# Moving row sums, results and the last normalisations of a language-model tower between VectorE, ScalarE and GpSimd

## The chip, the cores and the metric

The kernel runs on all 8 cores of one Trainium2 chip. The batch of 64 sequences is split, so each core works on its own 8 sequences. The time is the device time of the slowest core in microseconds (us). Five engines of a core run side by side, each through its own queue in the order in which the program was written, and wait for each other by semaphores: TensorE (PE, with its weight loads as PEld), VectorE (DVE), ScalarE (ACT), GpSimd (POOL) and SyncE (SP), which issues the transfers.

## The reference, cut to what matters

The computation is a tower of three parts: four layers of a state-space model on embedded tokens, one attention in which keys are spread over hashed buckets, and a linear layer on values rounded to an 8-bit float.

```python
for l in range(4):                       # x: (64, 128, 256)
    xp = x @ W_in.T; x_in, x_gate = split(xp)            # 256 -> 2 * 512
    u = silu(conv4(x_in) + cb)
    hs = scan(h = 0.95 * h + 0.05 * (u @ WB.T))
    y = (hs @ WC.T + Dv * u) * silu(x_gate)
    z = y @ Wo.T + x
    x = (z - mean(z)) * rsqrt(var(z) + 1e-5) * g + b
n = layernorm(x)
Q, K, V = n @ Wq.T, n @ Wk.T, n @ Wv.T                   # 16 channels a head, 16 heads
logits = tanh(K @ planes) / scale @ protos               # 8 tables of 16 buckets
probs = softmax(logits, over the 16 buckets of a table)
bucket_K, bucket_V = probs.T @ K, probs.T @ V
attn = softmax(Q @ bucket_K.T / 4)
h = x + (attn @ bucket_V) @ Wo.T + bo
x_q = float8_e4m3fn(clip(layernorm(h) / input_scale, -448, 448))
out = h + (x_q * input_scale) @ (weight_fp8 * weight_scale).T + bias
```

## The kernel before, in words

**The tower.** The tower is worked off in 16 steps (4 layers by 4 groups of two sequences, `STEPS` is 16 here; step STEPS-1 is the last). PE projects, DVE convolves (`tap`), scans and sums (`y_sum`, `y_gate`), ACT makes the activations and the rounded high parts, POOL the low parts (`split_u`, `split_y`). The end of a step is the normalisation of z: `z_stats` and `z_variance` (DVE), `z_scale` (POOL, the power -0.5) and `z_norm` (DVE, L950), which subtracts the mean and scales. For the last layer `z_norm` writes to xt, and POOL's `gains` multiplies and adds the layer's gain and shift.

**The attention.** For each of the 8 sequences b: PE `logits(b)`; DVE `most_logits(b, 0..3)` (L1039), the maxima of each table; PE `turn_logit_maxima` and `lower_logits` (subtract them); ACT `exp_logits(b, 0..3)` (L756); DVE `total(b, 0..1)` (L1046), the sums of the 16 exponentials of every bucket table, one instruction for half of the heads; DVE `total_reciprocal(b, 0..1)` (L1055); POOL `share(b, 0..3)` (L506), exponentials times reciprocals. Then PE `buckets(b)` (L1474), `scores(b)` (L1489), DVE `most_scores(b, 0..3)` (L1064), PE `turned_scores`, `lower_scores`, ACT `exp_scores`, PE `heads(b)` (L1547), DVE `heads_reciprocal(b)` (L1073) and `heads(b)` (L1080), PE `project(b)` (L1559). Three buffers `e` hold the exponentials of three sequences: emb, e_own and gate_all in the profile.

**The 8-bit layer.** For each b: DVE `residual_sum` (L1090, h), `sum_stats`, `sum_moments`, `sum_variance`; POOL `sum_scale` (L511) and `add_bias` (L519, hb); DVE `input_gain` (L1111), `input_shift` (L1116); ACT `scaled` (L799, v); DVE `clip`, `binade`, `step_size` (L1122, L1127, L1133) and `step_up`, `step_down` (L1139, L1146), which round to 8 bits; PE `turn_input` (L1568), ACT `take_input` (L807), PE `fp8_layer` (L1579), DVE `result` (L1154), and SP sends the result out.

**The order.** From the end of the tower on, every engine's order is written out by hand as a list of calls at the end of its block, and the lists interleave the 8 sequences. The eight banks of PSUM are handed on by a table, `tenants`: each bank has a list of what lives in it one after the other, and PE waits until the last reader of the tenant before is done (`await_vacant`). The kernel holds no planner of its own: table and lists stand there as they are.

## Time and profile before

| | |
|---|---|
| median of 3 runs | 332.13 us (331.74 to 333.1) |
| the profiled execution's own time | 334.14 us |
| its span, slowest core (core 1) | 332.3 us |
| spans of the 8 cores | 328.9 to 332.3 us |
| mean granted clock of the cores | 0.975 to 0.981 |
| busy, of the span | PE 304.8 us (92%), DVE 294.5 us (89%), ACT 231.4 us (70%), POOL 221.9 us (67%) |

The span runs from the first to the last instruction of a core; the profiled execution's own time is 1.8 us longer than the span of its slowest core, and 2.0 us longer than the median. All stretches below are given in microseconds from the span's start, on core 1. The steps of the tower take the time up to about 200 us, the attention and the 8-bit layer the rest. Durations of single instructions are means of a group where a group is shown, and a row of the timeline holds one instruction or a few merged ones (x2, x3), whose times overlap a little. The idle time in brackets is the engine's own, just before the row, with what ended it.

### The profile page before, as it was taken

Reading aid. Unit: us, or ns where it says so; the run is one execution under the profiler, and the core shown is the slowest. Engines: PE = TensorE matmul, PEld = TensorE weight load, DVE = VectorE, ACT = ScalarE, POOL = GpSimd, SP = SyncE. Lnnn points to the kernel's source line nnn. Section 1 sums busy time; section 2 is a strip of 40 time slices with the busy share of each in tenths; the row PEclk is TensorE's granted clock in tenths of the full one; section 3 lists DMA queues with packets and bytes.
Section 4 is the critical chain, followed back from the end, with each engine's and each line's share of the span. In section 5 each row is a group of like instructions: output and inputs, shape, how many; then the busy total and the mean of one; then the engine's idle time right before and its main releaser. Section 6 shows DMA issues by size and latency. Waiting matters only on the chain.

```text
span 332.3 us, 9821 instructions; the slowest of 8 cores (328.9 to 332.3 us)
## 1 busy us (share of the span) xinstructions
PE 304.8 (92%) x3756; PEld 282.8 (85%) x3756; DVE 294.5 (89%) x691; ACT 231.4 (70%) x462; POOL 221.9 (67%) x202
## 2 busy tenths in 40 slices
PE   5769999999999999999999889999999998897953
PEld 5669999999999999999999789678787885696842
DVE  2378998998999999999999988799878999999794
ACT  2379997798889878988887955885756485461711
POOL 7656899988886879886888988777530642551230
PEclk9769999999999999999999999999999999999995
DMA  5854601301220011010000000000000000000001
GB/s 115 195 144 82 172 16 49 112 25 40 65 82 29 6 63 65 2 34 34 32 2 1 2 0 2 3 4 2 2 4 2 2 22 2 16 22 2 4 33 48
DMA packets 8382, 12.75 MB, mean 38 GB/s; under 512 B 1552, under 2 KB 4752, under 8 KB 8336
## 3 DMA queue, kind: packets, MB, share of 16 engines
q1 hardware_dynamic: 7952, 11.08, 12.1%
q0 software_dynamic: 384, 1.05, 1.3%
q8 instruction: 30, 0.49, 0.6%
q14 instruction: 16, 0.13, 0.1%
HBM read 11.07 MB, written 1.05 MB: 36 GB/s over the span
## 4 chain that ended last, share of the span: by engine, by line
PE 68%; DVE 13%; issue 12%; ACT 3%; another core or an unknown queue 1%; POOL 1%; POOLq 0%; DVEq 0%; ACTq 0%
PE bank L1238 29%; PE bank L1299 13%; PE bank L1254 4%; PE bank L1272 2%; PE bank L1270 2%; PE bank L1287 2%; PE bank L1440 2%; PE bank L1322 2%; PE bank L1458 2%; PE bank L1474 2%; PE bank L1585 1%; PE bank L1489 1%; DVE nmx L1064 1%; DVE u_all L963 1%; DVE lmax L1039 1%
## 5 line engine op out<-in xcount | busy, mean ns | idle before, releaser
L963 DVE SCALAR_TENSOR_TENSOR u_all<-bank,par,u_all 128x254 f32<-128x254 f32 (+2 forms) x192 | 77.5, 466 | 8.3 <-ACT u_all L626 7.4
L1238 PE MATMUL bank<-xh,win_h 128*128 128x256 f32 x288 | 60.9, 294 | 5.0 <-DVE u_all L963 3.5
L1238 PE MATMUL bank<-xl,win_h 128*128 128x256 f32 x288 | 58.0, 284 | 0.0
L1238 PE MATMUL bank<-xh,win_l 128*128 128x256 f32 x288 | 57.9, 283 | 0.0
L1238 PEld LDWEIGHTS bank<-xh,win_h 128*128 128x128 f32 x288 | 45.1, 195 | 6.6 <-issue 6.3
L429 POOL TENSOR_TENSOR ul_all<-u_all,uh_all 128x512 fp32r<-128x512 f32 x32 | 41.3, 1294 | 8.0 <-ACT u_all L645 7.8
L1238 PEld LDWEIGHTS bank<-xh,win_l 128*128 128x128 f32 x288 | 45.2, 194 | 0.0
L1238 PEld LDWEIGHTS bank<-xl,win_h 128*128 128x128 f32 x288 | 44.9, 193 | 0.1
L435 POOL TENSOR_TENSOR yl<-u_all,yh 128x512 fp32r<-128x512 f32 x32 | 41.1, 1293 | 2.0 <-ACT yh L568 1.8
L1299 PE MATMUL bank<-wo_h,yh 128*128 128x256 f32 x128 | 36.0, 281 | 0.0
L1299 PE MATMUL bank<-wo_l,yh 128*128 128x256 f32 x128 | 35.7, 279 | 0.0
L1299 PE MATMUL bank<-wo_h,yl 128*128 128x256 f32 x128 | 35.7, 279 | 0.0
L626 ACT ACTIVATE u_all<-bank,par 128x256 f32<-128x256 f32 x64 | 32.4, 558 | 3.8 <-remote 3.5
L904 DVE SCALAR_TENSOR_TENSOR bank<-u_all,par,bank 128x256 f32<-128x256 f32 x64 | 28.9, 478 | 1.7 <-PE bank L1272 1.7
L568 ACT ACTIVATE yh<-u_all 128x512 fp32r<-128x512 f32 x32 | 20.1, 630 | 13.8 <-DVE u_all L913 10.1
L423 POOL TENSOR_TENSOR xl<-x_res,xh 128x512 fp32r<-128x512 f32 x15 | 19.5, 1300 | 12.5 <-ACT xh L560 12.4
L644 ACT ACTIVATE uh_all<-u_all 128x512 fp32r<-128x512 f32 x32 | 20.0, 626 | 9.2 <-DVE u_all L963 9.2
L1299 PEld LDWEIGHTS bank<-wo_h,yh 128*128 128x128 f32 x128 | 24.1, 188 | 0.0
L1299 PEld LDWEIGHTS bank<-wo_h,yl 128*128 128x128 f32 x128 | 24.0, 188 | 0.0
L1299 PEld LDWEIGHTS bank<-wo_l,yh 128*128 128x128 f32 x128 | 24.0, 188 | 0.0
L913 DVE TENSOR_TENSOR u_all<-bank,gate_all 128x512 f32<-128x512 f32 x32 | 21.8, 682 | 0.4
L506 POOL TENSOR_TENSOR e_own<-e_own,lrec 128x512 f32<-128x512 f32 x12 | 12.5, 1071 | 14.0 <-DVE lrec L1055 14.0
(185 smaller groups left out, 852.3 us busy)
## 6 DMA issues: line engine op xcount, KB each, us to landing
win_raw<-in_win SPq DMA_DIRECT2D x7, 512.0 KB
wo_raw<-in_wo SPq DMA_DIRECT2D x4, 512.0 KB, 4.8
wc_raw<-in_wc SPq DMA_DIRECT2D x8, 128.0 KB
out<-zn SPq DMA_DIRECT2D x8, 128.0 KB, 1.7
win_raw<-in_win SPq DMA_DIRECT2D x2, 256.0 KB
wb_raw<-in_wb SPq DMA_DIRECT2D x4, 128.0 KB
win_raw<-in_wqk SPq DMA_DIRECT2D x1, 512.0 KB
win_raw<-in_wv SPq DMA_DIRECT2D x1, 256.0 KB
```

What stands on the lines that cost most here:

```text
L423: nc.gpsimd.tensor_tensor(xl[s % XB][:], x_res[:, :, tokens(s)], xh[s % XB][:].bitcast(F32), ALU.subtract).then_inc(x_low, 1)
L429: nc.gpsimd.tensor_tensor(ul[s % 2][:, c], u[s % UB][:, c], uh[s % 2][:, c].bitcast(F32), ALU.subtract).then_inc(u_low, 1)
L435: nc.gpsimd.tensor_tensor(yl[:, c], u[s % UB][:, c], yh[:, c].bitcast(F32), ALU.subtract).then_inc(y_low, 1)
L568: nc.scalar.activation(yh[:, c], u[s % UB][:, c], ACT.Copy).then_inc(y_high, 1)
L626: last = nc.scalar.activation(u[i % UB][:, m], xin[p][:, m % 2], ACT.Identity, bias=par[:, k_par, 16 + m:17 + m], scale=par[:, k_par, 4 * ...
L644: nc.scalar.activation(uh[i % 2][:, c], u[i % UB][:, c], ACT.Silu)
L904: nc.vector.scalar_tensor_tensor(hc[p][:, m % 2], u[s % UB][:, m], par[:, s // G, 20 + m:21 + m], hc[p][:, m % 2], ALU.mult, ALU.add).then ...
L913: nc.vector.tensor_tensor(u[s % UB][:, c], hc[p], gate[s % 2][:, c], ALU.mult).then_inc(y_full, 1)
L963: nc.vector.scalar_tensor_tensor(dst[:, :, n:T], src[:, :, 0:T - n], par[:, k_par, 4 * m + 3 - n:4 * m + 4 - n], dst[:, :, n:T], ALU.mult, ...
L1238: last = nc.tensor.matmul(outp, l(k), r(k), start=(n == 0), stop=(n == 3 * chunks - 1))
L1254: last = nc.tensor.matmul(bu, wb_hl[s // G % 2][:, m, :], x[s % 2][:, m, :], start=(m + n == 0), stop=(m == MC - 1 and n == 1))
L1299: last = nc.tensor.matmul(z_of(s)[:, j, :], a[:, m, j * T:(j + 1) * T], w[b_][:, m, :], start=False, stop=(m == MC - 1 and n == 2), skip_g ...
```

## The change

**Row sums.** For the last five sequences (b from 3, `HALVED`) POOL first adds the upper 8 of a table's 16 exponentials to the lower 8 (`half_totals`, two instructions a sequence, 128x512 results in the new tile lpair), and DVE's `total` reduces 512 elements a partition instead of 1024. `total` now waits for POOL instead of for ACT.

**Results.** For the first six sequences (`ADDED`) ACT takes the 8-bit layer's product out of PSUM with its scale (`take_fp8`), and POOL adds hb (`result`, new on POOL). DVE keeps `result` for the last two. The results are written over xt, one place a sequence, so that no result waits for a transfer that has sent an earlier one.

**Last steps' rows.** In the last three steps (`SHIFTED`) ACT does `z_norm`, as scale times z plus shift; DVE makes that shift with one small instruction (`z_shift`).

**Last reciprocal.** For the last sequence PE's `heads` writes its two halves into two banks (heads and heads_late), and DVE takes reciprocal and product of each half by itself. For the last two sequences DVE makes v itself (`input_shift` is then a subtraction and a product on 128x256 in place of the 128x1 shift), and ACT's `scaled` is left out.

**Order.** The bank table and the order lists of all engines are rewritten from the tower's last step on. yh and yl move to another place in memory.

The diff, cut: of the tables only a line or two are kept.

```diff
@@ constants
+    SHIFTED = 3
+    ADDED = 6
+    HALVED = 3
+    LAST_HEADS = ("heads", "heads_late")
+    LAST = 2
@@ tiles
+        lpair = sb("lpair", [P, 2, HQ // 2, W, R // 2])
-        res = [zn[:, i] for i in range(2)]
+        res = [xt[:, b, :] for b in range(SEQS)]
@@ the banks' tenants, two of some 110 lines of the table
-                ("ts", 5, 0), ("heads", 4), ("scores", 7, 2), ("bt", 7), ("heads", 7), ("qv", 7),
...
+                ("scores", 6, 3), ("scores", 7, 0), ("ts", 7, 0), ("heads_late", 7), ("f", 4), ("qv", 7),
@@ SyncE
-                    sp.wait_ge(res_in, b + 1)
-                    sp.dma_start(out[b:b + 1, :, :].rearrange("b t d -> t (b d)"), res[b % 2]).then_inc(out_sent[b % 2], 16)
+                    sp.wait_ge(*((res_in, b + 1) if b < ADDED else (res_late, b - ADDED + 1)))
+                    sp.dma_start(out[b:b + 1, :, :].rearrange("b t d -> t (b d)"), res[b]).then_inc(out_sent[b % 2], 16)
@@ GpSimd
+                def half_totals(b, half):
+
+
+                    c = slice(2 * half, 2 * half + 2)
+                    pool.wait_ge(e_in, HQ * b + 2 * half + 2)
+                    pool.wait_ge(z_done, STEPS)
+                    if b > HALVED:
+                        pool.wait_ge(lsum_in, 2 * (b - 1) + half + 1)
+                    ev = e[b % ER][:, c, :].rearrange("p c (a r) -> p c a r", r=R)
+                    nc.gpsimd.tensor_tensor(lpair[:, half], ev[:, :, :, 0:R // 2], ev[:, :, :, R // 2:R], ALU.add
+                                            ).then_inc(lpair_in, 1)
+
...
+                def result(b):
+
+                    pool.wait_ge(f_taken, b + 1)
+                    pool.wait_ge(hb_in, b + 1)
+                    nc.gpsimd.tensor_tensor(res[b], res[b], hb[b % 3][:], ALU.add).then_inc(res_in, 1)
 
                 add_pos_late(4), split_x(1), add_pos_late(5), split_u(0, 0), add_pos_late(6), split_u(0, 1)
...
-                add_bias(1), sum_scale(1), share(4, 2), share(4, 3), add_bias(2), share(5, 0), share(5, 1)
+                share(4, 2), half_totals(5, 0), half_totals(5, 1), sum_scale(2), add_bias(2), share(4, 3)
@@ ScalarE
+                def z_norm(s, k):
+
+                    act.wait_ge(z_shifted, s - (STEPS - SHIFTED) + 1)
+                    nc.scalar.activation(xt[:, TS * (s - TURNED) + k, :], z_of(s)[:, k, :], ACT.Identity,
+                                         bias=zshift[:, k:k + 1], scale=zrstd[:, k:k + 1]).then_inc(z_normed, 1)
...
+                def take_fp8(b):
+
+                    act.wait_ge(f_in, b + 1)
+                    act.wait_ge(h_in, b + 1)
+                    act.wait_ge(scales, 4)
+                    nc.scalar.activation(res[b], bank_of("f", b)[:, 0:D], ACT.Copy, scale=scal[:, 5:6]).then_inc(f_taken, 1)
@@ VectorE
+                def z_shift(s):
+
+                    dve.wait_ge(z_rstd, s + 1)
+                    nc.vector.scalar_tensor_tensor(zshift[:], zmv[:, :, 0], -1.0, zrstd[:], ALU.mult, ALU.mult
+                                                   ).then_inc(z_shifted, 1)
 
...
-                    dve.wait_ge(e_in, HQ * b + 2 * half + 2)
-                    nc.vector.tensor_reduce(lsum[:, b % 2, c, :], e[b % ER][:, c, :].rearrange("p c (a r) -> p c a r", r=R),
-                                            AX.X, ALU.add).then_inc(lsum_in, 1)
+                    if b >= HALVED:
+                        dve.wait_ge(lpair_in, 2 * (b - HALVED) + half + 1)
+                        terms = lpair[:, half]
+                    else:
+                        dve.wait_ge(e_in, HQ * b + 2 * half + 2)
+                        terms = e[b % ER][:, c, :].rearrange("p c (a r) -> p c a r", r=R)
+                    nc.vector.tensor_reduce(lsum[:, b % 2, c, :], terms, AX.X, ALU.add).then_inc(lsum_in, 1)
...
 
                 def heads_reciprocal(b):
 
-                    dve.wait_ge(heads_in, b + 1)
                     if b:
                         dve.wait_ge(o_in, b)
-                    nc.vector.reciprocal(orec, bank_of("heads", b)[:, D:2 * D]).then_inc(orec_in, 1)
+                    if b == SEQS - 1:
+
+                        for k in range(KC):
+                            dve.wait_ge((heads_half, heads_in)[k], (1, b + 1)[k])
+                            nc.vector.reciprocal(orec[:, k * T:(k + 1) * T], bank_of(LAST_HEADS[k], b)[:, D + k * T:D + (k + 1) * T]
+                                                 ).then_inc(orec_in, 1)
+                    else:
+                        dve.wait_ge(heads_in, b + 1)
+                        nc.vector.reciprocal(orec, bank_of("heads", b)[:, D:2 * D]).then_inc(orec_in, 1)
 
                 def heads(b):
 
-                    dve.wait_ge(orec_in, b + 1)
                     if b >= 2:
                         dve.wait_ge(y_in, b - 1)
+                    if b == SEQS - 1:
+                        for k in range(KC):
+                            dve.wait_ge(orec_in, b + k + 1)
+                            c = slice(k * T, (k + 1) * T)
+                            nc.vector.tensor_tensor(o[b % 2][:, k, :], bank_of(LAST_HEADS[k], b)[:, c], orec[:, c], ALU.mult
+                                                    ).then_inc(o_in, 1)
+                        return
+                    dve.wait_ge(orec_in, b + 1)
                     nc.vector.tensor_tensor(o[b % 2][:].rearrange("p k t -> p (k t)"), bank_of("heads", b)[:, 0:D], orec,
                                                   ALU.mult).then_inc(o_in, 1)
...
                 def input_shift(b):
 
                     dve.wait_ge(gain2_in, b + 1)
+                    if b >= SEQS - LAST:
+
+                        dve.wait_ge(quant, b - 1)
+                        nc.vector.tensor_scalar(v[b % 2], h[b % 3][:], mv2[:, b, 0:1], gain2[:, b:b + 1], ALU.subtract,
+                                                ALU.mult).then_inc(v_late, 1)
+                        return
                     nc.vector.scalar_tensor_tensor(shift2[:, b:b + 1], mv2[:, b, 0:1], -1.0, gain2[:, b:b + 1], ALU.mult,
                                                    ALU.mult).then_inc(shift2_in, 1)
 
                 def clip(b):
 
-                    dve.wait_ge(v_in, b + 1)
+                    if b >= SEQS - LAST:
+                        dve.wait_ge(v_late, b + 1 - SEQS + LAST)
+                    else:
+                        dve.wait_ge(v_in, b + 1)
@@ result, VectorE
-                    if b >= 2:
-                        dve.wait_ge(out_sent[b % 2], 16 * (b // 2))
-                    nc.vector.scalar_tensor_tensor(res[b % 2], bank_of("f", b)[:, 0:D], scal[:, 5:6], hb[b % 3][:], ALU.mult,
-                                                         ALU.add).then_inc(res_in, 1)
+                    nc.vector.scalar_tensor_tensor(res[b], bank_of("f", b)[:, 0:D], scal[:, 5:6], hb[b % 3][:], ALU.mult,
+                                                   ALU.add).then_inc(res_late, 1)
@@ TensorE, heads and project
                     pe.wait_ge(es_in, HQ * b + HQ)
                     pe.wait_ge(bv_taken, b + 1)
                     pe.wait_ge(zeroed, 5)
+                    split = b == SEQS - 1
                     bank = bank_of("heads", b)
                     for k in range(KC):
+                        if split and k:
+
+                            await_vacant(pe, "heads_late", b)
+                            bank = bank_of("heads_late", b)
                         for first, part in ((0, lambda c, j: bv[:, b % 2, c, j, :]),
                                             (D, lambda c, j: count_ones[:, c // 2, :])):
                             for r in range(2):
                                 for j in range(HQ):
                                     last = nc.tensor.matmul(
                                         bank[j * W:(j + 1) * W, first + k * T:first + (k + 1) * T], part(c, j),
-                                        et[b % 2][:, j, c, :], start=(first + c == 0), stop=(first > 0 and c == 3),
-                                        skip_group_check=True)
+                                        et[b % 2][:, j, c, :], start=(first + r == 0 and (split or k == 0)),
+                                        stop=(first > 0 and r == 1 and (split or k == 1)), skip_group_check=True)
+                        if split and k == 0:
+                            last.then_inc(heads_half, 1)
                     last.then_inc(heads_in, 1)
 
                 def project(b):
                     pe.wait_ge(o_in, b + 1)
                     pe.wait_ge(raw_loaded["o"], 16 * (LAYERS + 1))
                     for k in range(KC):
+                        if b == SEQS - 1 and k:
+                            pe.wait_ge(o_in, b + k + 1)
                         last = nc.tensor.matmul(bank_of("y", b)[:, 0:D], o[b % 2][:, k, :], awo[:, k, :], start=(k == 0),
                                                 stop=(k == KC - 1))
```

What moves where, at the three places that matter. First ScalarE's queue where the tower ends and the attention begins (nt are the rows of the first layer norm, kt the keys, emb the first sequence's exponentials, xt the tower's output). Before:

```order
L691 ACTIVATE xh<-bank 128x512
L747 ACTIVATE lmax_t<-bank 128x128
L700 ACTIVATE kt<-bank 128x512
L756 ACT_TABLE_LOAD
L756 ACTIVATE emb<-bank 128x512 x3
L678 ACTIVATE nt<-xt,shift_n,rstd 128x256
L756 ACTIVATE emb<-bank 128x512
```

The same place now:

```order
L705 ACTIVATE xt<-bank,zrs 128x256 x2
L732 ACTIVATE xh<-bank 128x512
L788 ACTIVATE lmax_t<-bank 128x128
L741 ACTIVATE kt<-bank 128x512
L705 ACTIVATE xt<-bank,zrs 128x256 x2
L797 ACT_TABLE_LOAD
L797 ACTIVATE emb<-bank 128x512 x3
L719 ACTIVATE nt<-xt,shift_n,rstd 128x256 x2
L797 ACTIVATE emb<-bank 128x512
```

Two pairs of `z_norm` (L705) have come in, the second of them between the keys and the table load that stands ahead of the first exponential.

Second VectorE's queue from sequence 3's gain to the score maxima of sequence 6 (lsum<-e_own is the row sum of sequence 7, nmx the score maxima, the u_all rows the 8-bit rounding of sequence 3). Before:

```order
L1111 TENSOR_TENSOR gain2<-rstd2,scal 128x1
L1046 TENSOR_REDUCE lsum<-e_own 128x64
L1116 SCALAR_TENSOR_TENSOR shift2<-mv2,gain2 128x1
L1055 RECIPROCAL lrec<-lsum 128x64 x2
L1122 TENSOR_SCALAR u_all<-u_all 128x256
L1127 TENSOR_SCALAR u_all<-u_all 128x256
L1133 TENSOR_SCALAR u_all<-u_all 128x256
L1064 TENSOR_REDUCE nmx<-bank6 128x4
```

Now:

```order
L1185 TENSOR_TENSOR gain2<-rstd2,scal 128x1
L1196 SCALAR_TENSOR_TENSOR shift2<-mv2,gain2 128x1
L1115 RECIPROCAL lrec<-lsum 128x64
L1107 TENSOR_REDUCE lsum<-lpair 128x64
L1205 TENSOR_SCALAR u_all<-u_all 128x256
L1210 TENSOR_SCALAR u_all<-u_all 128x256
L1216 TENSOR_SCALAR u_all<-u_all 128x256
L1222 TENSOR_TENSOR u_all<-u_all 128x256
L1115 RECIPROCAL lrec<-lsum 128x64
L1229 TENSOR_TENSOR u_all<-u_all 128x256
L1124 TENSOR_REDUCE nmx<-bank6 128x4
```

The sums read lpair, the second reciprocal comes only after four of the five rounding steps, and both additions of the rounding (L1222, L1229) now stand ahead of the maxima.

Third TensorE's queue at the last heads (x_res holds the last sequence's exponentials, u_all the rounded input that is turned, wo_raw<-o is `project`). Before, from the end of heads(6):

```order
L1568 MATMUL bank<-ident,u_all 128x128 x2
L1547 MATMUL bank<-x_res,bv 32x128 x8
L1547 MATMUL bank<-x_res,count_ones 32x128 x8
L1547 MATMUL bank<-x_res,bv 32x128 x8
L1547 MATMUL bank<-x_res,count_ones 32x128 x8
L1568 MATMUL bank<-ident,u_all 128x128 x2
L1559 MATMUL bank<-wo_raw,o 128x256 x2
```

Now:

```order
L1632 MATMUL bank<-x_res,bv 32x128 x8
L1632 MATMUL bank<-x_res,count_ones 32x128 x8
L1632 MATMUL bank<-x_res,bv 32x128 x8
L1632 MATMUL bank<-x_res,count_ones 32x128 x8
L1648 MATMUL bank<-wo_raw,o 128x256 x2
L1657 MATMUL bank<-ident,u_all 128x128 x4
L1648 MATMUL bank<-wo_raw,o 128x256 x2
```

Heads(7) follows heads(6) directly, and the two turned inputs stand behind project(6).

## Rows read from the trace of the kernel before

**Rows 1.** Stretches: us; PE, PEld, DVE, ACT, POOL busy (instructions); clock; DMA share; GB/s.

```profile
193.50:215.60 22.10, 21.43 (x217) 18.86 (x217) 18.52 (x49) 13.78 (x26) 17.63 (x16) 1.00 0.01 2
215.60:258.50 42.90, 41.74 (x818) 34.10 (x818) 38.87 (x66) 28.53 (x62) 19.92 (x21) 1.00 0.01 3
258.50:313.00 54.50, 48.82 (x1084) 40.94 (x1088) 52.76 (x108) 29.00 (x68) 22.84 (x26) 1.00 0.03 10
313.00:332.30 19.30, 10.79 (x138) 8.44 (x130) 13.63 (x36) 4.31 (x10) 2.56 (x4) 0.83 0.10 36
```

**Rows 2.** The chain that ended last; start us, us, what.

```profile
255.74 1.01 DVE lsum L1046
```

**Rows 3.** Timeline of VectorE: the tower's last z_norm; start us, us, what.

```profile
210.14 0.99 DVE L950 TENSOR_SCALAR xt<-bank,zmv,zrstd 128x256 f32<-128x256 f32 x2
```

**Rows 4.** ScalarE's group of 128x256 by form, 200 to 333; busy us, mean ns.

```profile
L678 ACT ACTIVATE nt<-xt,shift_n,rstd 128x256 f32<-128x256 f32 x6 | 3.4, 608 | 0.0
```

**Rows 5.** Timeline of ScalarE around the table load.

```profile
210.10 1.28 ACT L756 ACT_TABLE_LOAD   x1
211.39 1.58 ACT L756 ACTIVATE emb<-bank 128x512 f32<-128x512 f32 x3
```

**Rows 6.** Timeline of TensorE there: the logits of sequence 1.

```profile
212.20 1.17 PE L1440 MATMUL bank<-protos,th 32*128 32x128 f32 x32
```

**Rows 7.** VectorE's groups by form, 200 to 333; busy us, mean ns, idle before.

```profile
L1046 DVE TENSOR_REDUCE lsum<-e_own 128x64 f32<-128x1024 f32 x6 | 7.1, 1202 | 0.9 <-ACT e_own L756 0.9
...
L1154 DVE SCALAR_TENSOR_TENSOR zn<-bank,scal,hb 128x256 f32<-128x256 f32 x8 | 3.7, 471 | 2.5 <-PE bank L1579 2.5
...
L1127 DVE TENSOR_SCALAR u_all<-u_all 128x256 uint32<-128x256 uint32 x8 | 3.0, 380 | 0.1
L1133 DVE TENSOR_SCALAR u_all<-u_all 128x256 f32<-128x256 f32 x8 | 3.0, 375 | 0.1
L1111 DVE TENSOR_TENSOR gain<-rstd,scal 128x1 f32<-128x1 f32 x8 | 2.9, 366 | 1.4 <-POOL rstd L511 1.3
L1122 DVE TENSOR_SCALAR u_all<-u_all 128x256 f32<-128x256 f32 x8 | 2.8, 356 | 0.1
...
L1116 DVE SCALAR_TENSOR_TENSOR shift<-mv,gain 128x1 f32<-128x1 f32 x8 | 1.8, 227 | 0.0
```

**Rows 8.** Timeline of VectorE from the last logit maxima to the score maxima.

```profile
280.34 2.48 DVE L1039 TENSOR_REDUCE lmax<-bank 128x32 f32<-128x512 f32 x4
...
286.25 2.41 DVE L1064 TENSOR_REDUCE nmx<-bank 128x4 f32<-128x512 f32 x4
```

**Rows 9.** GpSimd's groups by form, 200 to 333.

```profile
L506 POOL TENSOR_TENSOR e_own<-e_own,lrec 128x512 f32<-128x512 f32 x12 | 12.5, 1071 | 14.0 <-DVE lrec L1055 14.0
...
L519 POOL TENSOR_TENSOR hb<-h,bias 128x256 f32<-128x256 f32 x8 | 5.8, 726 | 16.3 <-DVE h L1090 16.3
...
L444 POOL TENSOR_TENSOR xt<-xt,gain 128x512 f32<-128x512 f32 x2 | 2.6, 1298 | 0.3 <-DVE xt L950 0.3
```

**Rows 10.** Timeline of TensorE there: scores(4).

```profile
284.70 1.17 PE L1489 MATMUL bank<-bkt,qm 32*128 32x128 f32 x32
```

**Rows 11.** Timeline of VectorE at the end: the last reciprocal, the last rounding.

```profile
316.84 1.76 DVE L1073 RECIPROCAL u_all<-bank 128x256 f32<-128x256 f32 x1
...
326.19 0.42 DVE L1146 TENSOR_TENSOR u_all<-u_all 128x256 f32<-128x256 f32 x1
```

**Rows 12.** Timeline of VectorE: short instructions alone and beside GpSimd.

```profile
248.49 0.16 DVE L1111 TENSOR_TENSOR gain<-rstd,scal 128x1 f32<-128x1 f32 x1 [0.67 <-POOL rstd L511]
...
274.01 0.98 DVE L1111 TENSOR_TENSOR gain<-rstd,scal 128x1 f32<-128x1 f32 x1
...
295.67 0.95 DVE L1122 TENSOR_SCALAR u_all<-u_all 128x256 f32<-128x256 f32 x1
```

**Rows 13.** Timeline of GpSimd beside them.

```profile
273.92 2.07 POOL L506 TENSOR_TENSOR gate_all<-gate_all,lrec 128x512 f32<-128x512 f32 x2
...
295.41 4.26 POOL L506 TENSOR_TENSOR e_own<-e_own,lrec 128x512 f32<-128x512 f32 x4 [2.30 <-DVE lrec L1055]
```

264 lines of the change are left out of this document (145 added, 119 removed), and 14 rows, old and new, of the table tenants.

## The prediction

> **What bounds the kernel now.** I read the busy times by stretch first [rows 1], because an average over the span hides that the bound changes. From 193.5 to 215.6 us and from 215.6 to 258.5 us TensorE is busy 21.4 of 22.1 us and 41.7 of 42.9 us: it is the bound, and VectorE has 3.6 and 4.0 us to spare. From 258.5 to 313.0 us it is the other way round: VectorE is busy 52.8 of 54.5 us, TensorE 48.8. GpSimd has 31.7 us free there, ScalarE 25.5. The chain that ended last says the same: it runs over TensorE until a row sum of sequence 4 on VectorE [rows 2], and from there mostly over VectorE. So what is taken off VectorE is worth nothing before about 255 us, nearly its own length behind it, but only while TensorE keeps up: TensorE's slack in the second stretch is 5.7 us in all. The last 19 us are a chain of dependent steps with VectorE in most of them.
>
> **Last steps' rows (cost).** The change takes six `z_norm` rows off VectorE, which cost 0.99 us a pair [rows 3], and puts them on ScalarE at 0.61 us each [rows 4], overlapping to some 1.1 us a pair. All three pairs stand where TensorE is the bound, so VectorE's 3.0 us buy nothing. The third pair is the one that hurts. Today ScalarE takes the keys, loads the exponential's table from 210.10 to 211.38, and the first exponential follows at once [rows 5]; TensorE's logits of sequence 1 at 212.20 [rows 6] wait for it, since a bank of theirs held logits(0, 0), and still does in the new table. The new order puts the last step's two rows between the keys and the load. They can't start before the place of VectorE's own pair today, 210.14 [rows 3], since they need the same scale and one more short instruction. So the load starts at about 210.2 + 1.1 = 211.3 instead of 210.10, and TensorE, which is the bound, comes 1.2 us late. Bounds: nothing if the load is hidden after all, 2.0 us if the new short shift instruction is also held up (below). I take **+1.2 us**.
>
> **Row sums up to sequence 4 (nothing).** Sequence 3's two reduces get shorter, but lie in TensorE's stretch, where VectorE's slack of 4.0 us covers also the wait for GpSimd's additions. A wait of 1.3 us more stands ahead of sequence 4's first sum, behind which the score maxima of sequence 3 are queued; they wait for TensorE until about 258.5 anyhow. In turn the second sum of sequence 4 moves behind that point, so 0.6 us of VectorE's work comes into its own stretch. Lost cover would cost up to 1.3 us.
>
> **Row sums of sequences 5 to 7 (gain).** A sum over 128x1024 takes 1.20 us [rows 7]. The trace has none over 512 from SBUF; the nearest row is the maxima over 128x512 from PSUM, four in 2.48 us, 0.62 us each [rows 8]. I take 0.56 us less a sum (1.20 less the 0.62 and a little; bounds 0.50 and 0.60, half of the whole), six times: 3.4 us. The other side is GpSimd: two 128x512 additions a sequence, between 1.07 us (a product with a repeated operand) and 1.30 us (two full operands, the nearest) [rows 9], so 2.6 us each for four sequences, 10.4 us in all, into 31.7 us of free time.
>
> **Results (gain).** `result` costs 0.47 us on VectorE [rows 7]; with overlap about 0.43. Three of the six moved (0 to 2) lie in VectorE's stretch, 1.3 us; three (3 to 5) in the last 19 us between rounding steps, another 1.3 us. ScalarE and GpSimd take them at about 0.6 and 0.73 us [rows 4, 9], beside other work. The place of its own for each result is worth nothing: no wait for a transfer shows on VectorE.
>
> **What of this is not kept.** Two places in VectorE's stretch are filled exactly by what is taken away. From the end of the last logit maxima (280.34 + 2.48 = 282.8) to the score maxima of sequence 4 at 286.25 [rows 8] VectorE does sums, reciprocals and a result; TensorE needs until 284.70 + 1.17 [rows 10] for the scores, of which 3.1 us lie behind the maxima. VectorE's filling shrinks from 3.5 to about 2.1 us, so it then waits 1.0 us. Between the maxima of sequences 6 and 7 there is a similar place worth 0.4 us. So 1.4 us are given back. The stretch gives 3.4 + 1.3 - 0.6 - 1.4 = **-2.7 us**.
>
> **The end (gain).** The last reciprocal takes 1.76 us, from 316.84 [rows 11]. Halved, its first half can start before TensorE's second half is through: 0.9 us less. Heads(7) no longer waits behind a turned input (0.4 us), and v of the last two sequences is made on VectorE in about 0.3 us instead of a shift, a hop to ScalarE and back; VectorE is full there, so that hop was mostly covered and I count 0.1. With the results: 1.3 + 0.9 + 0.4 + 0.1 = **-2.7 us**. What follows the last rounding step (326.19) is not shortened: the last turned input is no longer behind a product, but its own product is.
>
> **VectorE beside GpSimd (cost).** The same 128x1 gain takes 0.16 us alone and 0.98 us where GpSimd's share started 0.09 us earlier; a rounding step of 128x256 takes 0.95 us beside four back-to-back shares [rows 12, 13] and ends where one of them ends. The groups tell the whole price: the gains and shifts average 0.37 and 0.23 us, where one alone takes 0.15; the three kinds of rounding steps average 0.36 to 0.38 [rows 7], where I estimate 0.28 for one left alone (that is what is left for seven of the eight if one took about 1.0 us as in [rows 12]). Over eight instructions each this is 1.7 + 0.6 + 0.7 + 0.8 + 0.7, some 4.5 us of hold-ups, while GpSimd was busy 22.8 + 2.6 us [rows 1]. The change adds there eight additions of 1.30 and six of 0.73 us, 14.8 us. In proportion that is +2.6 us; the new order puts two rounding steps of sequence 3 where GpSimd has only two shares to run, so I take **+1.7 us**. Bounds: 0, if the new instructions fall beside maxima and reciprocals, which aren't slowed, and +7 us, if each of the 14 holds one short instruction for half a microsecond.
>
> The Trainium skill (SBUF — State Buffer, "Who interferes with whom") says that a VectorE instruction with two inputs in SBUF, and one in a two-port mode such as `tensor_scalar`, locks GpSimd out or is locked out for a whole instruction, while `tensor_reduce` never is. The rows agree for gain and rounding. By that rule the 16 additions of the rounding, none of which met GpSimd in this trace, are exposed too, and the sum would lean to the upper bound.
>
> **The sum** against the profiled execution's own time: 334.14 + 1.2 - 2.7 - 2.7 + 1.7 = 331.6 us; its span would be 332.3 - 2.5 = 329.8 us. The median of the runs shown is 2.0 us below the profiled one, so I say 332.13 - 2.5 = **329.6 us**.
>
> **Rivals.** *All of the relief is kept* (chance 0.25). The order lists are new from one end to the other; if the rounding steps fill the two waits (+1.4 us back), the table load doesn't reach TensorE (+1.2), and contention stays as it is (+1.7), the sum is 332.13 - 6.8 = 325.3 us; with one or two of the three, 327 to 328. For it: VectorE has nearly no idle time for 50 us, so any work taken is work saved. Against it: TensorE's slack is 5.7 us, and the load's place is in the order lists.
>
> *TensorE takes over at once* (0.20). It is busy 90% of VectorE's stretch already [rows 1]. If its waits don't shrink when VectorE is faster, because buckets(b) now waits for shares that stand behind added GpSimd work (share(4, 3) stands behind two half sums, a scale and a bias), the stretch gives 0.7 instead of 2.7: 331.6 us, within 0.5% of before. A halved reduce that costs as much as a whole one would end here too.
>
> *GpSimd holds VectorE up* (0.13), the slower side. The mechanism is that of [rows 12, 13], the place the rounding of sequences 3 to 7 and the short gains, and above all the last ten microseconds, where GpSimd now adds three results and a bias between the last rounding steps. It decides from +4.2 us of added hold-ups (then the whole change is worth nothing); at the upper bound of 7 the time is 329.6 + 5.3 = 334.9 us.
>
> **How the numbers follow.** Forecast 0.42 (328.2 to 331.0 us), all kept 0.25 (325.0 to 328.2), TensorE 0.20 (331.0 to 333.0), GpSimd 0.13 (from 333.0). About 0.5%, 1.66 us, is what a measurement can tell from no change, so faster means under 330.5 us and slower over 333.8. Faster: 0.25 and 0.36 of the forecast's 0.42, 0.61. Same: 0.20 and the other 0.06, 0.26. Slower 0.13. The range leaves out GpSimd's case and a little below the first rival: 325.0 to 333.0 us.
>
> **What the profile after would show.** The table load starting 1 us or more later than the keys' end, and logits of sequence 1 as late against the keys; sums from lpair at 0.62 to 0.68 us; VectorE waiting about 1 us for TensorE ahead of sequence 4's score maxima; gains and rounding steps beside GpSimd's additions at 0.7 to 1.3 us; a reciprocal of 128x128 at 0.9 us. I am wrong if the span moved up to 258 us (then the load or the tower's end weighs otherwise), or if short instructions beside GpSimd cost no more in total than the 4.5 us of before.

## The result, and the profile after

The changed kernel takes 339.42 us (median of 6 runs) against 332.31 in the same series: ratio 1.0204, interval 1.0173 to 1.0235. It is slower by about 2% (the interval lies on both sides of 2% and wholly above 1), where 329.6 us was predicted; the range (325.0 to 333.0) misses it too. One of the six runs took 364.41 us, with four cores at a lower clock than the others, and is left out of the ratio. The profiled execution has a span of 337.8 us on core 4.

Busy time by stretch, the stretches cut at the same events as in [rows 1]; same columns:

```profile
195.40:218.80 23.40, 20.59 (x209) 17.64 (x208) 17.64 (x44) 15.43 (x30) 16.21 (x15) 1.00 0.01 2
218.80:262.20 43.40, 41.58 (x819) 34.07 (x820) 36.52 (x66) 28.46 (x63) 25.35 (x26) 1.00 0.01 3
262.20:318.10 55.90, 49.55 (x1092) 40.69 (x1094) 52.39 (x107) 30.03 (x72) 32.59 (x35) 1.00 0.03 10
318.10:337.80 19.70, 10.67 (x130) 8.42 (x122) 13.94 (x33) 4.25 (x11) 4.97 (x7) 0.76 0.11 35
```

The first stretch is 1.3 us longer. In the third VectorE was to lose 4 us of work; it lost 0.4 (52.76 to 52.39), and the stretch grew by 1.4. (On the other cores the third stretch is longer still, as core 4 is the one whose clock didn't fall there; see below.) GpSimd got 9.8 us more. VectorE's groups of the whole stretch from 203 us (busy us, mean ns, idle before), against [rows 7]:

```profile
L1107 DVE TENSOR_REDUCE lsum<-lpair 128x64 f32<-128x512 f32 x10 | 6.6, 661 | 5.9 <-POOL lpair L524 5.9
L1222 DVE TENSOR_TENSOR u_all<-u_all 128x256 f32<-128x256 f32 x8 | 4.6, 580 | 0.1
L1205 DVE TENSOR_SCALAR u_all<-u_all 128x256 f32<-128x256 f32 x8 | 4.1, 508 | 0.0
L1210 DVE TENSOR_SCALAR u_all<-u_all 128x256 uint32<-128x256 uint32 x8 | 3.7, 461 | 0.1
...
L1136 DVE RECIPROCAL u_all<-bank 128x128 f32<-128x128 f32 x2 | 1.8, 922 | 0.0
```

The short sums took 0.66 us each, as foreseen, but VectorE stood 5.9 us waiting for them. Both waits stand ahead of the first sums of sequences 3 and 4; those of 5 to 7 waited for no addition:

```profile
241.72 0.69 DVE L1107 TENSOR_REDUCE lsum<-lpair 128x64 f32<-128x512 f32 x1 [3.79 <-POOL lpair L524]
...
260.73 0.69 DVE L1107 TENSOR_REDUCE lsum<-lpair 128x64 f32<-128x512 f32 x1 [2.07 <-POOL lpair L524]
```

`step_up` (L1222), `clip` (L1205) and `binade` (L1210) got dearer: before, they took 3.4, 2.8 and 3.0 us. The row of `step_up` before:

```profile
L1139 DVE TENSOR_TENSOR u_all<-u_all 128x256 f32<-128x256 f32 x8 | 3.4, 420 | 0.1
```

Where did 7 us go? To answer that, every kernel below is compared with before by the positions of five events. A position is the start of the event, counted from a mark: ScalarE's load of the temperature's table (at 183.62 us on the core of the page before, 184.13 after). The table gives the median over the eight cores, minus the same of before. The median of the mark itself lies at 180.1 to 181.8 us, without a pattern by kernel, and is taken for noise of the tower. Behind the mark, kernels with the same code agree within about 0.1 us. Differences in us at: the exponent's table load (at 26.4 us behind the mark in before), the logit maxima of 5 (78.7), the exponents of 7 (101.4), the last reciprocal (133.3), the last rounding (142.7):

| kernel | load | maxima 5 | exp. 7 | recip. | rounding | ratio to before |
|---|---|---|---|---|---|---|
| the change | +2.8 | +3.1 | +6.0 | +5.1 | +6.4 | 1.0204 (1.0173-1.0235) |
| rows_on_dve | +0.9 | +1.1 | +4.1 | +3.2 | +4.4 | 1.011 (1.002-1.020) |
| sums_on_dve | +2.8 | +3.4 | +7.6 | +6.4 | +7.7 | 1.0205 (1.012-1.029) |
| results_on_dve | +2.8 | +3.2 | +6.1 | +4.6 | +6.3 | 1.0158 (1.007-1.025) |
| three_undone | +0.9 | +1.5 | +5.8 | +5.3 | +7.0 | 1.0175 (1.006-1.029) |
| maxima_first | +2.8 | +3.5 | +4.0 | +3.1 | +4.4 | 1.0109 (1.004-1.018) |
| repaired | +0.7 | +1.6 | +1.7 | +0.8 | +2.0 | 1.0051 (1.003-1.007) |
| last_rows_behind | +1.4 | +3.0 | +5.8 | +4.9 | +6.2 | 1.0226 (1.019-1.026) |
| shift_clear | +3.4 | +4.1 | +6.8 | +5.9 | +7.1 | 1.0214 (1.018-1.025) |
| three_results_back | +2.8 | +3.1 | +6.0 | +5.1 | +6.4 | 1.0224 (1.018-1.027) |
| old_lists_tail | -0.1 | -0.1 | 0.0 | -0.2 | +0.1 | 1.0033 (1.001-1.006) |
| old_lists_sums | -0.1 | +1.3 | +5.1 | +3.7 | +3.6 | 1.0155 (1.010-1.021) |
| old_lists_moves | 0.0 | +1.4 | +5.7 | +4.4 | +6.1 | 1.0213 (1.016-1.027) |
| late_sums | -0.1 | -0.2 | +0.4 | 0.0 | 0.0 | 1.0021 (1.000-1.004) |
| late_sums_results | 0.0 | -0.1 | +1.7 | +1.5 | +1.8 | 1.006 (1.004-1.008) |
| delayed_maxima | 0.0 | +0.1 | +3.0 | +2.7 | +2.7 | 1.0067 (1.004-1.009) |

So the change lost 2.8 us in the head, 2.9 between the maxima of 5 and the exponents of 7, got 0.9 back, and lost 1.2 at the end (6.36 less 5.13). Behind the last rounding it gained 0.6 (5.7 instead of 6.2 us to the end). That is 5.8 us of the 7.1; the rest lies ahead of the mark or between the median and the slowest core, and isn't divided here.

### The profile page after: what moved, and what is told of

Same layout as the page of the kernel before. It is cut to its first block, busy times and chain, and to the rows that moved or that the text cites. A ratio compares the mean times of both kernels' runs of the same rounds, so it can differ in the third digit from the quotient of the medians.

```text
span 337.8 us, 9853 instructions; the slowest of 8 cores (334.7 to 337.8 us)
## 1 busy us (share of the span) xinstructions
PE 307.3 (91%) x3756; PEld 284.0 (84%) x3756; DVE 292.8 (87%) x684; ACT 235.4 (70%) x472; POOL 239.2 (71%) x218
## 3 DMA queue, kind: packets, MB, share of 16 engines
q0 software_dynamic: 384, 1.05, 1.3%
HBM read 11.07 MB, written 1.05 MB: 36 GB/s over the span
## 4 chain that ended last, share of the span: by engine, by line
PE 57%; DVE 19%; issue 9%; POOL 5%; ACT 5%; DMA 4%; DVEq 0%; ACTq 0%; POOLq 0%; SPq 0%
PE bank L1318 26%; PE bank L1379 11%; PE bank L1334 4%; DVE lmax L1095 4%; PE bank L1350 2%; PE bank L1352 2%; DVE u_all L1140 2%; DMA wb_raw<-in_wb 2%; PE bank L1367 2%; DVE nmx L1124 2%; PE bank L1402 2%; DVE lsum L1107 2%; DMA emb<-in_tok_emb,idx 2%; PE bank L1632 2%; POOL emb L532 1%
## 5 line engine op out<-in xcount | busy, mean ns | idle before, releaser
L435 POOL TENSOR_TENSOR xl<-x_res,xh 128x512 fp32r<-128x512 f32 x15 | 19.5, 1299 | 12.6 <-ACT xh L595 12.5
L1095 DVE TENSOR_REDUCE lmax<-bank 128x32 f32<-128x512 f32 x32 | 20.3, 679 | 1.2 <-PE bank L1520 1.1
```

The source lines that it names most:

```text
L435: nc.gpsimd.tensor_tensor(xl[s % XB][:], x_res[:, :, tokens(s)], xh[s % XB][:].bitcast(F32), ALU.subtract).then_inc(x_low, 1)
L1095: nc.vector.tensor_reduce(lmax[:, b % 2, q, :], bank_of("logits", b, q)[:].rearrange("p (a r) -> p a r", r=R), AX.X, ALU.max, negate=True) ...
```

## Experiments: what each move is worth

**rows_on_dve**, in VectorE's list (the first pair behind `scale_protos()`), and in ScalarE's, for k = 1, 2, 3:

```
- z_shift(STEPS - k)
+ z_norm(STEPS - k, 0), z_norm(STEPS - k, 1)
...
- z_norm(STEPS - k, 0), z_norm(STEPS - k, 1)
```

> The changed kernel with the last three steps' rows back on VectorE, all else as changed. Held-shift theory (the 128x2 shift, right behind GpSimd's power, meets GpSimd's next addition, and ScalarE's last pair stands ahead of the exponent table): exp_logits(0) starts 3 to 3.5 us earlier, the kernel takes 335.5 to 336.5 us (ratio to before 1.010 to 1.013). Rival, the lists and the moved yh and yl cost the 3.5 us: within 1 us of the changed kernel, 338.5 to 339.5 us.

The ratio came (1.011), but the exponents of 0 start 1.9 us earlier and not 3 to 3.5: 1.9 of the head's 2.8 us are the rows' move. The 0.9 left come with what else is new there, the lists and the bank table. The cause I gave for the 1.9 is not borne out, below.

**sums_on_dve**, **results_on_dve** (with the results at before's places in VectorE's list), and **three_undone**, which has both and rows_on_dve:

```
- HALVED = 3
+ HALVED = 8
...
- ADDED = 6
+ ADDED = 0
```

> The changed kernel without GpSimd's ten half sums; VectorE sums 1024 numbers for every sequence. Contention theory (the additions on GpSimd hold VectorE's short instructions up between 268 and 282 us, and delay the shares of sequence 4): the 3.3 us lost from the logit maxima of 5 to those of 7 are back, less 2 us of longer sums: 337 to 338 us. Rival, VectorE's order lost them: the longer sums add to it, 340 to 342 us.

> The changed kernel with all eight results on VectorE. If the six results moved are worth what the prediction took (0.4 to 0.5 us each in the middle, 1.3 us at the end), 341 to 342 us. If their GpSimd and ScalarE parts delay as much as they relieve, 339 to 339.8 us.

> All three moves undone; what is left of the change: the lists of all engines, the bank table, the halved last reciprocal, the last two rows v on VectorE. If the losses are the three moves': 330 to 331.5 us (the end's 1 to 2 us gained). If the lists lose: 333 us or more.

The contention theory of the first one fell: without GpSimd's additions the stretch from maxima 5 to exponents 7 is 1.3 us longer, not shorter. (That is by the positions; the ratios, 1.0205 and 1.0204, don't tell the two apart. TensorE's clock fell on all eight cores there, so a part of the 1.3 may be its.) The results are worth nothing either way (6.3 against 6.4 at the last rounding). With all three undone the kernel is still 7.0 us late there. What is left then is mostly the order and the bank table, so I looked for what VectorE does ahead of the logit maxima of 6.

**maxima_first**: VectorE's list only:

```
- most_logits(6, 0), most_logits(6, 1), clip(2), most_logits(6, 2), binade(2)
- most_logits(6, 3), step_size(2), heads_reciprocal(3), step_up(2), heads(3), step_down(2)
+ most_logits(6, 0), most_logits(6, 1), most_logits(6, 2), most_logits(6, 3)
+ heads_reciprocal(3), clip(2), heads(3), binade(2), step_size(2), step_up(2), step_down(2)
...
- binade(1), total_reciprocal(4, 1)
...
+ most_scores(3, 3), total_reciprocal(4, 1)
```

> The changed kernel with VectorE's list of before at two places: total_reciprocal(4,1) ahead of the logit maxima of 5, and clip(2), binade(2), step_size(2) behind the maxima of 6 and not between them. In the kernel with all three moves undone the stretch from the maxima of 5 to those of 7 was still 4.3 us longer than before, so the order is the suspect. Order theory: 2 to 3 us of that stretch come back, 336.5 to 337.5 us at a time before of 332.3 (ratio 1.012 to 1.016). Contention theory: GpSimd's half sums lost them, nothing changes (ratio 1.020).

2.4 us of the stretch's 2.9 came back; as the earlier reciprocal puts the maxima of 5 back by 0.4, 2.0 are left at the exponents of 7. Timeline of VectorE in the changed kernel (start us, us, what): two rounding steps stand between the maxima, and both are held up by GpSimd's four shares of 5:

```profile
277.88 1.27 DVE L1095 TENSOR_REDUCE lmax<-bank 128x32 f32<-128x512 f32 x2
279.07 1.05 DVE L1205 TENSOR_SCALAR u_all<-u_all 128x256 f32<-128x256 f32 x1
280.04 0.68 DVE L1095 TENSOR_REDUCE lmax<-bank 128x32 f32<-128x512 f32 x1
280.64 0.54 DVE L1210 TENSOR_SCALAR u_all<-u_all 128x256 uint32<-128x256 uint32 x1
281.11 0.68 DVE L1095 TENSOR_REDUCE lmax<-bank 128x32 f32<-128x512 f32 x1
```

```profile
277.89 4.20 POOL L532 TENSOR_TENSOR gate_all<-gate_all,lrec 128x512 f32<-128x512 f32 x4
```

In maxima_first the four maxima are one row:

```profile
276.83 2.47 DVE L1095 TENSOR_REDUCE lmax<-bank 128x32 f32<-128x512 f32 x4
```

**TensorE's clock.** TensorE waits for these maxima. Its timeline on core 3 of the changed kernel, then its stretches there (columns of [rows 1]):

```profile
277.83 0.44 PE L1657 MATMUL bank<-ident,u_all 128*128 128x128 f32 x2 [1.29 <-ACT qm L762]
279.96 0.30 PE L1529 MATMUL bank<-ident,lmax 128*128 128x128 f32 x1 [1.70 <-DVE lmax L1095]
280.20 1.38 PE L1554 MATMUL bank<-e_own,win_raw 128*32 128x128 f32 x32
281.51 2.09 PE L1538 MATMUL bank<-spread,lmax_t 32*128 32x512 f32 x8
```

```profile
266.00:276.50 10.50, 10.46 (x198) 8.47 (x197) 10.43 (x20) 6.76 (x14) 7.36 (x8) 1.00 0.05 16
276.50:280.00 3.50, 0.52 (x7) 0.27 (x3) 3.50 (x7) 1.27 (x3) 3.50 (x4) 1.00 0.00 0
280.00:283.00 3.00, 3.00 (x41) 1.79 (x45) 2.88 (x5) 1.15 (x3) 0.13 (x1) 0.64 0.01 3
283.00:287.00 4.00, 4.00 (x77) 3.19 (x74) 2.06 (x4) 2.94 (x8) 2.17 (x2) 0.84 0.02 4
```

On core 4, whose clock stayed up, behind the same wait:

```profile
281.93 0.30 PE L1529 MATMUL bank<-ident,lmax 128*128 128x128 f32 x1 [1.70 <-DVE lmax L1095]
282.16 1.08 PE L1554 MATMUL bank<-e_own,win_raw 128*32 128x128 f32 x32
```

The same place in before:

```profile
276.75 0.30 PE L1449 MATMUL bank<-ident,lmax 128*128 128x128 f32 x1 [1.50 <-DVE lmax L1039]
276.99 1.08 PE L1474 MATMUL bank<-e_own,win_raw 128*32 128x128 f32 x32
278.00 1.14 PE L1458 MATMUL bank<-spread,lmax_t 32*128 32x512 f32 x8
```

In the 3.5 us from 276.5 TensorE is busy for 0.52. Then the granted clock is 0.64 on average, so part of the stretch is at 1.2 GHz and not 2.4, and eight matrix instructions take 2.09 us and not 1.14. This happened on seven of the eight cores. On them the stretch from maxima 5 to exponents 7 took 25.4 to 25.5 us (one 26.7), on core 4, with the same waits, 24.6; before has 22.6 to 22.8 and maxima_first 23.1 on every core. So the clock costs 0.9 us (2.1 on the one), and two rounding steps and a late reciprocal 1.5. The other 0.5 is still there in maxima_first. The Trainium skill (TensorE: Matmul & The Clock Gate, Part 1) says that the clock follows how busy the array has lately been, 1.2 GHz when idle and 2.4 GHz when busy. Core 3's rows agree: 0.64 on average behind 3.5 us with 0.52 busy, 0.84 in the 4 us after that. Why core 4 kept its clock they don't show.

**delayed_maxima**, on before, tests it without any other part of the change:

```
 def most_logits(b, q):
+    for extra in range(3 if (b, q) == (6, 0) else 0):
+        nc.vector.tensor_reduce(spare[:, extra, :], <the same maxima>)
```

> Before with three more reductions of 0.6 us on VectorE ahead of the logit maxima of 6, into a tile of their own: a pure delay of 1.8 us. In the changed kernel TensorE stood still for 3.5 us there with one instruction between, and its next instructions took twice as long. Clock theory: the idle time here becomes 3.5 us too, the matrix instructions behind it take 0.12 us and not 0.06, and the delay costs more than itself, 2.5 to 4 us. Rival, a delay costs what it is: 1.8 us or less.

Timeline of TensorE:

```profile
275.30 0.45 PE L1453 MATMUL bank<-ident,lmax 128*128 128x128 f32 x1 [3.07 <-DVE lmax L1043]
275.67 1.94 PE L1478 MATMUL bank<-e_own,win_raw 128*32 128x128 f32 x32
277.54 2.09 PE L1462 MATMUL bank<-spread,lmax_t 32*128 32x512 f32 x8
```

The wait is 3.07 us, where 3.5 was expected. The delay of 1.8 us put the end of the maxima back by 1.6, and the exponents of 7 by 3.0. On the slowest core, whose rows these are, the granted clock is 0.50 over the 3 us from 275.0. One core waited as long (3.02 us) and kept its clock at 1.00, and there the stretch is only 1.6 us longer than before. So a delay at this place costs more than itself, and the core whose clock stayed up shows that the clock makes the difference.

## Experiments: the moves in the old order

The three **old_lists** kernels have the changed kernel's functions with the lists and bank table of before. In _tail, heads(7) and the last reciprocal are in halves and v is late; _sums has only the half sums (for 7 ahead of `add_bias(3)`); _moves has both and the six results.

```
- ("ts", 7, 2), ("f", 4)
+ ("ts", 7, 2), ("heads_late", 7), ("f", 4)
...
- scaled(6), scaled(7), take_input(6)
+ take_input(6)
...
- share(b, 0)
+ half_totals(b, 0), half_totals(b, 1), share(b, 0)
```

> Before's lists with the changed end alone: heads(7) and its reciprocal in halves, the last two rows v on VectorE; results, sums and rows as before. Prediction's terms for these: 0.9 and 0.1 us gained: ratio 0.996 to 0.998. If the halves of the reciprocal only move the wait: 1.000.

> Before's lists with GpSimd's half sums for 3 to 7 alone. Taking them out of the changed kernel cost 1.3 us: if the same holds here, ratio 0.995 to 0.997. If the list of before leaves them no room on GpSimd (the shares of 5 behind 2.5 us of additions), 1.000 to 1.004.

> Before's lists and banks with the half sums, the six results and the changed end, the rows kept on VectorE. If the new lists and the rows on ScalarE are the loss: 0.990 to 0.996 of before. If the moves themselves lose: 1.002 or more.

**_tail** moves no event behind the mark by more than 0.2 us: no gain of 0.9. VectorE had hardly waited for heads(7) before (0.12 us), so the first half starts 0.2 us earlier, and two halves take 1.84 us and not 1.76. (The runs' 0.3% is not in these events; what it is stays open.) **_sums**, the half sums alone, lose 3.6 us at the last rounding, far more than either reading of the expectation had. Timeline of VectorE:

```profile
237.33 0.69 DVE L1102 TENSOR_REDUCE lsum<-lpair 128x64 f32<-128x512 f32 x1 [3.41 <-POOL lpair L524]
...
257.23 0.69 DVE L1102 TENSOR_REDUCE lsum<-lpair 128x64 f32<-128x512 f32 x1 [2.12 <-POOL lpair L524]
...
272.39 0.69 DVE L1102 TENSOR_REDUCE lsum<-lpair 128x64 f32<-128x512 f32 x1 [2.06 <-POOL lpair L524]
```

A half sum spares VectorE 0.54 us and puts a 1.27 us addition, and whatever GpSimd has queued ahead of it, between the exponent and the sum. At 5 that was the bias of 2, which waits for VectorE itself. TensorE's wait for the maxima of 6 became 3.1 us and the clock fell on seven cores.

**_moves** is as late at the last rounding as the changed kernel (6.1 against 6.4 us), though it has before's lists and banks and the rows on VectorE. So the second reading came: in before's order too the moves lose, at the places given to them there, and the new lists can't be the whole cause.

**late_sums**: on the old lists, half sums for 5 to 7 only.

```
+ HALVED = 5
...
- share(4, 3), add_bias(2)
+ share(4, 3), half_totals(5, 0), half_totals(5, 1), add_bias(2)
```

> Before's lists with half sums for 5, 6 and 7 alone, those of 5 ahead of add_bias(2) on GpSimd. With them behind it VectorE had waited 2.06 us for the first one of 5, and 3.4 and 2.2 us at 3 and 4. Queue theory (an addition pays only where VectorE reaches the sum after GpSimd has finished): these waits are gone, 1 to 3 us gained, ratio 0.991 to 0.998. Contention theory (two engines reading and writing the same memory): the loss stays, 1.003 or more.

The wait is gone:

```profile
268.13 0.67 DVE L1102 TENSOR_REDUCE lsum<-lpair 128x64 f32<-128x512 f32 x1
269.55 0.64 DVE L1102 TENSOR_REDUCE lsum<-lpair 128x64 f32<-128x512 f32 x1
```

So the queue made the loss between the maxima of 5 and the exponents of 7 (3.8 us there in _sums, 0.6 here). The run also takes out the half sums of 3 and 4, and with them the 1.4 us ahead of the maxima of 5. But 3.2 us less of reduces are worth nothing either: the other events are where they were, the exponents of 7 are 0.4 us later, the ratio is 1.002.

**late_sums_results**: late_sums with results 0 to 2 moved, on GpSimd where it is idle; for the first:

```
- take_queries(2, 1)
+ take_queries(2, 1), take_fp8(0)
...
- share(5, 3)
+ share(5, 3), result(0)
```

> Before with half sums of 5 to 7 and results 0 to 2 on ScalarE and GpSimd, each at a place where GpSimd is idle. If VectorE is still what the middle waits for, 1.4 us less of its work is worth 0.5 to 1.5 us: ratio 0.996 to 0.999 of before. If the middle now hangs on TensorE and ScalarE in turn: 1.001 to 1.003, like the half sums alone.

Slower than either reading, by the clock. TensorE's wait is 0.4 us longer than before's 1.50: the maxima of 6 end 0.3 us later, as they do in late_sums (0.4), and TensorE is ready for them 0.1 us earlier, where in late_sums it was 0.25 later. On six of eight cores the clock fell behind it:

```profile
276.71 0.45 PE L1525 MATMUL bank<-ident,lmax 128*128 128x128 f32 x1 [1.93 <-DVE lmax L1090]
277.09 1.94 PE L1550 MATMUL bank<-e_own,win_raw 128*32 128x128 f32 x32
```

Those six need 24.4 to 24.5 us for the stretch, the other two, with waits of 1.89 and 1.93, need 23.2.

## Experiments: the head and the end

Timelines of VectorE and GpSimd in the changed kernel's head: the shift of 128x2, usually 0.15 us, is held up by GpSimd's addition that started just ahead of it.

```profile
192.37 1.12 DVE L997 SCALAR_TENSOR_TENSOR zrs<-zmv,zrs 128x2 f32<-128x2 f32 x1
...
205.93 1.23 DVE L997 SCALAR_TENSOR_TENSOR zrs<-zmv,zrs 128x2 f32<-128x2 f32 x1
...
212.10 0.15 DVE L997 SCALAR_TENSOR_TENSOR zrs<-zmv,zrs 128x2 f32<-128x2 f32 x1
```

```profile
192.20 1.28 POOL L512 TENSOR_TENSOR xt<-xt,bo 128x512 f32<-128x512 f32 x1
...
205.85 1.29 POOL L512 TENSOR_TENSOR xt<-xt,bo 128x512 f32<-128x512 f32 x1
```

ScalarE (the last pair, the load):

```profile
212.29 1.02 ACT L705 ACTIVATE xt<-bank,zrs 128x256 f32<-128x256 f32 x2 [0.35 <-DVE zrs L997]
213.33 1.28 ACT L797 ACT_TABLE_LOAD   x1
```

**last_rows_behind**, and below the line of dots **shift_clear** (and its first shift moved behind `states(STEPS - 1)`):

```
- z_norm(STEPS - 1, 0), z_norm(STEPS - 1, 1), exp_logits(0, 0), exp_logits(0, 1)
+ exp_logits(0, 0), exp_logits(0, 1), z_norm(STEPS - 1, 0), z_norm(STEPS - 1, 1)
...
- z_shift(STEPS - 2), most_logits(0, 1), most_logits(0, 2)
+ most_logits(0, 1), most_logits(0, 2), z_shift(STEPS - 2)
- z_norm(STEPS - 2, 0), z_norm(STEPS - 2, 1), norm_high(1)
+ norm_high(1), z_norm(STEPS - 2, 0), z_norm(STEPS - 2, 1)
```

> The changed kernel with the last step's two rows on ScalarE behind the second exponent instead of ahead of the table load. If their place ahead of the load costs the 1.9 us of the head: the load 1 to 1.5 us earlier, 337.5 to 338.5 us. If the earlier rows and the held shift cost it: nothing changes.

> The changed kernel, rows on ScalarE, with each 128x2 shift moved to where GpSimd is idle and norm_high(1) ahead of the second pair of rows. If the two held shifts (1.12 and 1.25 us where 0.14 is usual) are half of the head's 1.9 us: logits(1) start 0.6 to 1 us earlier. If the pair of rows of the last step (1.13 us on ScalarE, which TensorE waits for at logits(1)) is all of it: nothing changes.

Neither came as expected. **last_rows_behind**: the load is 1.4 us earlier, but TensorE's logits of 1 start 0.1 us later, the exponents of 1 are only 0.5 earlier, those of 2 only 0.2. The bank table says why: `("logits", 1, 2)` is the first in a bank that holds the last step's z until its rows are read (`z_normed`), and `("logits", 1, 1)` follows `("logits", 0, 0)`, whose exponent must be made. Before, VectorE read the rows; now ScalarE does both, one behind the other at either place.

**shift_clear**: VectorE spends 0.64 and 0.34 us on the shifts instead of 1.12 and 1.23, but both now stand later in its list, the rows wait for the shift, and what stands behind them waits for the rows. The load and the logits of 1 start 0.6 us later, and TensorE now waits 2.6 us ahead of these logits instead of 1.4. Behind that its clock fell on seven of eight cores (0.57 to 0.65 over the next 4 us), and on the slowest one the logits took 1.74 us and not 1.17:

```profile
213.22 1.74 PE L1520 MATMUL bank<-protos,th 32*128 32x128 f32 x32 [2.58 <-ACT emb L797]
```

On the core whose clock stayed at 1.00 the exponents of 1 are 0.6 us later than in the changed kernel, on the others 1.1 to 1.2. So what the held-up shifts cost is not shown: the run cleared them only by moving them back. The head's 1.9 us come with the rows on ScalarE (rows_on_dve). That they are the longer chain of shift and rows ahead of the banks, with the last pair's 1.0 us in it, is argued from the bank table and not shown by a run.

**three_results_back**, with results 3 to 5 at before's places in VectorE's list:

```
- ADDED = 6
+ ADDED = 3
```

> The changed kernel with results 3 to 5 back on VectorE. Hold-up theory for the end (VectorE's shift, gain, step_up, clip of the last two rows stood beside GpSimd's results and bias sums at 0.47 to 0.94 us each where before had 0.15 to 0.43): from sum_variance(7) to step_down(7) 1 us less, in all 0.5 to 1 us faster than the changed kernel. The prediction's term (results 3 to 5 worth 1.3 us): 1.3 us slower.

Neither came: every position is unchanged to 0.1 us. Timelines of VectorE and GpSimd at the end of the changed kernel, against 0.16, 0.15 (a shift), 0.43 and 0.29 us for the same steps before:

```profile
327.68 0.67 DVE L1185 TENSOR_TENSOR gain<-rstd,scal 128x1 f32<-128x1 f32 x1
328.38 0.78 DVE L1193 TENSOR_SCALAR u_all<-h,mv,gain 128x256 f32<-128x256 f32 x1
329.08 0.94 DVE L1222 TENSOR_TENSOR u_all<-u_all 128x256 f32<-128x256 f32 x1
329.95 0.81 DVE L1205 TENSOR_SCALAR u_all<-u_all 128x256 f32<-128x256 f32 x1
```

```profile
327.62 0.72 POOL L545 TENSOR_TENSOR hb<-h,bias 128x256 f32<-128x256 f32 x1
328.29 1.45 POOL L551 TENSOR_TENSOR xt<-xt,hb 128x256 f32<-128x256 f32 x2
329.70 0.90 POOL L545 TENSOR_TENSOR hb<-h,bias 128x256 f32<-128x256 f32 x1
```

The three results spare VectorE 1.4 us. In three_results_back the same four steps take 0.67, 0.41, 0.42 and 0.29 us, 1.4 less in all, while a `step_size` there takes 0.84 instead of 0.29 beside GpSimd's bias sums. So most of what is spared goes into hold-ups.

**repaired**: rows_on_dve and maxima_first together, and

```
- norm_shift(1), z_stats(STEPS - 2, 0), z_stats(STEPS - 2, 1), z_variance(STEPS - 2)
+ z_stats(STEPS - 2, 0), z_stats(STEPS - 2, 1), z_variance(STEPS - 2), norm_shift(1)
```

> The changed kernel with the rows on VectorE, the logit maxima of 6 in one piece, and the shift of the second norm behind the variance of the next step as before. Taken apart, these gave back 1.9, 2.0 and (unmeasured) up to 0.9 us. If the parts add up: 334 to 335.5 us at a time before of 332.4, ratio 1.005 to 1.009. If they overlap: 1.010 or more.

The parts add up: 1.9 (rows), 2.0 (order of the maxima) and 0.2 (the shift) make 4.1 of 6.4, measured 4.4. The remaining 0.7 of the head and the end's 1.2 are left, and their causes stay open: the end's loss is there without the six results too (1.7 in results_on_dve, from the last reciprocal to the last rounding). No kernel tried beats the one before.

## Why the prediction was wrong, point by point

- *Last steps' rows, +1.2 (0 to 2.0)*: measured +1.9, inside the bounds. The load came late as described, but wasn't the limit by itself: with the load 1.4 us earlier (last_rows_behind) the logits of 1 were no earlier. By the bank table the last z's bank is the other half, and the chain of shift and rows put norm_low(1) back as well (1.45 us later than before, 0.9 in rows_on_dve). The head lost another 0.9 from the new lists and banks, which the sum didn't have at all.
- *Sums up to 4, nothing*: right in the changed lists (+0.3 from load to maxima 5, in spite of waits of 3.79 and 2.07 us). Without the list's arrangement they cost 1.4 (old_lists_sums): the cover named was needed.
- *Sums of 5 to 7 and results 0 to 2, -3.4 - 1.3, with +0.6 moved in and +1.4 not kept: stretch -2.7*: the step that failed. The reduces' size was right (0.66 us where 0.62 to 0.68 was expected), and by the positions taking the half sums out costs 1.3 us. But the step treated VectorE's stretch as a sum of durations. What counts there is when the logit maxima of 6 end, and the new list put clip(2), binade(2) and total_reciprocal(4, 1) ahead of that: +1.5, and +0.9 more by the clock, where the prediction had TensorE's clock nowhere. It took the lists as the place of single terms, and didn't walk VectorE's list to each event that TensorE waits for. Result from maxima 5 to the last reciprocal: +2.0, not -2.7 with a part of the +1.7. Late_sums adds that the gain isn't there in before's order either: 3.2 us less of reduces, without a wait for them, moved nothing forward.
- *The end, -2.7*: the halved reciprocal takes 2 times 0.92 us, and the halves gained 0 (old_lists_tail), since VectorE hadn't waited for heads(7); the row that would have said so, the 0.12 us of idle time ahead of the last reciprocal, wasn't used. Results 3 to 5: 0 net. The 0.4 for the turned input was not tried by itself. Up to the last rounding the end lost 1.2, behind it it gained 0.6, where "not shortened" was said.
- *VectorE beside GpSimd, +1.7 (0 to 7)*: the rival's mechanism is there. Clip, binade and the two additions of the rounding cost 16.0 us and not 12.5, and the two shifts in the head about 2 us more than usual, while step_size and the gains took 0.5 and 0.2 less. The Trainium skill (SBUF — State Buffer, "Who interferes with whom") says that additions with two SBUF inputs are exposed; one `step_up` took 1.24 us while GpSimd ran a share and a half sum, where 0.42 is usual, so the trace agrees. But the rival had it as the whole loss. Shown is, at one place, that the order decides what a hold-up costs: maxima_first puts clip(2) (1.05 us) and binade(2) (0.54) behind the maxima, and gets 2.4 us of the stretch back.
- *TensorE takes over through late shares*: buckets(4) stands directly behind the turned maxima of 6, 4.7 us later than before where these maxima end 4.6 later, so not through the shares; but late_sums shows the stretch doesn't shorten with 3.2 us less on VectorE. That half of this rival was right.
- The prediction named as a sign of being wrong that the span moves ahead of 258 us. That sign came: the load is 2.8 us late, not 1.2, and the maxima of 5 are 3.1 late.
